# Attention and a routed feed-forward layer: block numbers loaded eight at a time, the bias ahead of the product, three operand buffers, region ends zeroed earlier

### What does this kernel compute?

```python
x = x + attention(layernorm(x), qw, kw, vw, ow)
t = layernorm(x)
logits = t @ Wg + bg
score, idx = top_k(logits, 2);  score = softmax(score)
h = einsum('td,edf->etf', t, W1) + b1[:, None, :]
a = where(even_expert, gelu(h), silu(h))
y = einsum('etf,efd->etd', a, W2) + b2[:, None, :]
x = x + einsum('te,etd->td', comb(idx, score), y)
```

### What was edited?

The table is laid out in columns of which the late part begins at a multiple of 8. Each engine loads its block numbers in chunks of up to 8 (blocks 0 to 7, 8 to 15, 16, 17 to 24, 25 to 32, 33 to 38), where it first needs one of them. VectorE does `add_b1` of a beat ahead of the `multiply` of the block before, ScalarE `tanh` ahead of `gelu`. `h_s` and `a_s` get three buffers instead of two, `down` and what follows it come a beat later, and `y_s` has 8 buffers instead of 4. SyncE zeroes the region ends after it has issued block 14. In `combine`, ScalarE weighs the second result, and VectorE adds it in one instruction per batch.

```diff
-WRITES = 4
+WRITES = 8
+RING_A = 3
+CHUNK = 8
+LATE_AT = -(-EARLY_BLOCKS // CHUNK) * CHUNK
+AT_END = LATE_AT + LATE_BLOCKS
...
-        def load_table(engine, first, end):
+        column = lambda s: s if s < EARLY_BLOCKS else s - EARLY_BLOCKS + LATE_AT
+        def load_table(engine, s):
+            first = column(s)
+            end = min(first + CHUNK, EARLY_BLOCKS if s < EARLY_BLOCKS else AT_END)
...
+        def starts_chunk(s):
+            return 0 <= s < ALL_BLOCKS and column(s) % CHUNK == 0
...
SyncE
-            at = load_table(mybir.EngineType.SP, 0, EARLY_BLOCKS)
-            for s in range(EARLY_BLOCKS):
+            for s in range(ALL_BLOCKS):
+                if starts_chunk(s):
+                    sp.wait_ge(table_ready, tables_for(s))
+                    at.update(load_table(mybir.EngineType.SP, s))
...
                 load_block(s, at[s])
-            sp.wait_ge(ends_ready, 1)
...
-            at = load_table(mybir.EngineType.SP, EARLY_BLOCKS, ALL_BLOCKS)
...
+                if s == EARLY_BLOCKS - 3:
+                    sp.wait_ge(ends_ready, 1)
...
+                    for e in range(EXPERTS):
+                        sp.dma_start(x_rows[bass.ds(rows[e], P)], zeros[:, :]).then_inc(ends_zeroed, 16)
TensorE
-                if beat - 2 == EARLY_BLOCKS:
-                    pe.wait_ge(table_ready, BATCHES - 1)
-                    at.update(load_table(mybir.EngineType.PE, EARLY_BLOCKS, ALL_BLOCKS))
...
-                if 0 <= beat - 2 < ALL_BLOCKS:
-                    down(beat - 2, at[beat - 2])
+                if starts_chunk(beat - 3):
+                    pe.wait_ge(table_ready, tables_for(beat - 3))
+                    at.update(load_table(mybir.EngineType.PE, beat - 3))
+                if 0 <= beat - 3 < ALL_BLOCKS:
+                    down(beat - 3, at[beat - 3])
ScalarE
+                if 0 <= beat < ALL_BLOCKS:
+                    tanh(beat)
...
                 if 0 <= beat - 1:
                     gelu(beat - 1, at[beat - 1])
-                if 0 <= beat < ALL_BLOCKS:
-                    tanh(beat)
+            for b in range(BATCHES):
+                act.wait_ge(y_loaded[b], 16)
+                for t in range(TILES):
+                    last = nc.scalar.activation(y_f[:, b, t, P:], y_f[:, b, t, P:], ACT.Copy, scale=shares[:, b, 1, t:t + 1])
+                last.then_inc(weighed, 1)
VectorE
-                if 0 <= beat - 1 < ALL_BLOCKS:
-                    multiply(beat - 1)
-                if 0 <= beat - 3 < ALL_BLOCKS:
-                    save_y(beat - 3, at[beat - 3])
+                if starts_chunk(beat):
+                    dve.wait_ge(table_ready, tables_for(beat))
+                    at.update(load_table(mybir.EngineType.DVE, beat))
...
                 if 0 <= beat < ALL_BLOCKS:
                     add_b1(beat, at[beat])
                     address(beat)
+                if 0 <= beat - 1 < ALL_BLOCKS:
+                    multiply(beat - 1)
+                if 0 <= beat - 4 < ALL_BLOCKS:
+                    save_y(beat - 4, at[beat - 4])
...
combine
+                dve.wait_ge(weighed, b + 1)
+                nc.vector.tensor_tensor(xs[:, b], xs[:, b], y_f[:, b, :, P:], ALU.add).then_inc(out_ready, 1)
```

More of the change, by code:

```diff
@@ L208, in build @@
         x2n_t = sb("x2n_t", [P, SEQ])
-        first_s = sb("first_s", [P, 2, SEQ], F32R)
         gate_f = sb("gate_f", [P, 8, TILES, EXPERTS])
@@ L249, in build @@
         block_f = sb("block_f", [P, LATE_BLOCKS])
-        table = sb("table", [P, ALL_BLOCKS], I32)
+        table = sb("table", [P, AT_END], I32)
         unused = sb("unused", [P, LATE_BLOCKS])
@@ L258, in build @@
         xt_s = sb("xt_s", [P, 2, P])
-        h_s = sb("h_s", [P, 2, FF])
+        h_s = sb("h_s", [P, RING_A, FF])
         t_s = sb("t_s", [P, 2, FF])
-        a_s = sb("a_s", [P, 2, 2, FF])
+        a_s = sb("a_s", [P, RING_A, 2, FF])
         scale_s = sb("scale_s", [P, ALL_BLOCKS])
         y_s = sb("y_s", [P, WRITES, P])
-        to_s = sb("to_s", [P, 2 * STAGED], I32)
+        to_s = sb("to_s", [P, 2 * WRITES], I32)
         y_f = p_t[:, 0, 0:BATCHES * CHOICES * SEQ].rearrange("p (b t d) -> p b t d", b=BATCHES, t=TILES)
@@ L272, in build @@
         ps_first = [banks[:, 6], banks[:, RING]]
-        first_hi = [first_s[:, 0], first_s[:, 1]]
+        first_hi = [h_s[:, 0].bitcast(F32R), h_s[:, 1].bitcast(F32R)]
         ps_h, ps_xt, ps_y = banks[:, 0:2], banks[:, 2:4], banks[:, 4:6]
@@ L311, in build @@
         y_loaded = [sem(f"y_loaded_{b}") for b in range(BATCHES)]
+        weighed = sem("weighed")
         out_ready, out_stored = sem("out_ready"), sem("out_stored")
@@ L326, in load_table, with tables_for @@
                 skip_runtime_bounds_check_because="the table holds blocks counted on the chip, all within x_rows")
-            return dict(zip(range(first, end), values))
+            return dict(zip(range(s, s + end - first), values))
+        def starts_chunk(s):
+            return 0 <= s < ALL_BLOCKS and column(s) % CHUNK == 0
+        def tables_for(s):
+            return BATCHES - 1 if s >= EARLY_BLOCKS else BATCHES - 2
         expert_of = lambda block: block // REGION
@@ L415, in spread_done @@
                 sp.wait_ge(rows_spread[b], 16 * CHOICES * TILES)
-            sp.wait_ge(table_ready, BATCHES - 2)
-            at = load_table(mybir.EngineType.SP, 0, EARLY_BLOCKS)
-            for s in range(EARLY_BLOCKS):
+            at = {}
+            for s in range(ALL_BLOCKS):
+                if starts_chunk(s):
+                    sp.wait_ge(table_ready, tables_for(s))
+                    at.update(load_table(mybir.EngineType.SP, s))
                 if s == 0:
@@ L424, in _ @@
                     spread_done(BATCHES - 2)
+                if s == EARLY_BLOCKS:
+                    spread_done(BATCHES - 1)
+                    sp.wait_ge(ends_zeroed, 16 * EXPERTS)
                 load_block(s, at[s])
-            sp.wait_ge(ends_ready, 1)
[L427 to L433, removed]
-            at = load_table(mybir.EngineType.SP, EARLY_BLOCKS, ALL_BLOCKS)
[L435 to L438, removed]
+                if s == EARLY_BLOCKS - 3:
+                    sp.wait_ge(ends_ready, 1)
+                    _, rows = nc.values_load_multi_w_load_instructions(
+                        ends[0:1, :], engines=(mybir.EngineType.SP,), min_val=0, max_val=(EXPERTS * REGION - 1) * P,
+                        skip_runtime_bounds_check_because="a region's start and the tokens counted in it, at most TOKENS")
+                    sp.wait_ge(zero_ready, 1)
+                    for e in range(EXPERTS):
+                        sp.dma_start(x_rows[bass.ds(rows[e], P)], zeros[:, :]).then_inc(ends_zeroed, 16)
             for s in range(ALL_BLOCKS - WRITES, ALL_BLOCKS):
@@ L590, in down @@
                 for f in range(FT):
-                    last = nc.tensor.matmul(ps_y[:, s % 2, 0:P], a_s[:, s % 2, 0, f * P:(f + 1) * P],
+                    last = nc.tensor.matmul(ps_y[:, s % 2, 0:P], a_s[:, s % RING_A, 0, f * P:(f + 1) * P],
                                             w2_s[:, bass.ds(expert_of(at), 1), f].rearrange("p a d -> p (a d)"),
@@ L598, in _ @@
                 attention(*event)
-            pe.wait_ge(table_ready, BATCHES - 2)
-            at = load_table(mybir.EngineType.PE, 0, EARLY_BLOCKS)
-            for beat in range(-1, ALL_BLOCKS + 2):
+            at = {}
+            for beat in range(-1, ALL_BLOCKS + 3):
                 for event in TAIL.get(beat, ()):
@@ L692, in tanh @@
                     act.wait_ge(multiplied, s - 1)
-                nc.scalar.activation(t_s[:, s % 2], h_s[:, s % 2], ACT.Tanh, scale=0.5).then_inc(tanh_ready, 1)
+                nc.scalar.activation(t_s[:, s % 2], h_s[:, s % RING_A], ACT.Tanh, scale=0.5).then_inc(tanh_ready, 1)
             def gelu(s, at):
                 act.wait_ge(multiplied, s + 1)
-                nc.scalar.activation(a_s[:, s % 2, bass.ds(expert_of(at) % 2, 1)].rearrange("p a f -> p (a f)"),
-                                     h_s[:, s % 2], ACT.Gelu).then_inc(gelu_ready, 1)
+                nc.scalar.activation(a_s[:, s % RING_A, bass.ds(expert_of(at) % 2, 1)].rearrange("p a f -> p (a f)"),
+                                     h_s[:, s % RING_A], ACT.Gelu).then_inc(gelu_ready, 1)
             for event in MAIN:
                 attention(*event)
-            act.wait_ge(table_ready, BATCHES - 2)
-            at = load_table(mybir.EngineType.Activation, 0, EARLY_BLOCKS)
+            at = {}
             for beat in range(-1, ALL_BLOCKS + 1):
@@ L709, in _ @@
                     save_xt(beat + 1)
-                if beat - 1 == EARLY_BLOCKS:
-                    act.wait_ge(table_ready, BATCHES - 1)
-                    at.update(load_table(mybir.EngineType.Activation, EARLY_BLOCKS, ALL_BLOCKS))
+                if 0 <= beat < ALL_BLOCKS:
+                    tanh(beat)
+                if starts_chunk(beat - 1):
+                    act.wait_ge(table_ready, tables_for(beat - 1))
```

(55 more changed lines are left out.)

### What did one profiled run look like?

How to read it: one execution, slowest core, us unless ns; L and a number is a source line. 1 busy time by engine, 2 the same in 40 slices (tenths; PEclk the granted TensorE clock), 3 DMA queues, 4 the chain that set the end, 5 groups by cost and what they waited for, 6 DMA issues and landing times.

```text
span 359.3 us, 6811 instructions
## 1 busy us (share of the span) xinstructions
PE 273.9 (76%) x1871; PEld 190.6 (53%) x1871; DVE 257.2 (72%) x1011; ACT 180.7 (50%) x361; POOL 140.9 (39%) x188
## 2 busy tenths in 40 slices
PE   0269986999999998999699847899654379999600
PEld 0125644556566544665355413798654379898500
DVE  4869985688888977889978561888850337777536
ACT  1040674576866767667477731565441146666300
POOL 6900132122223365243652465157761224444410
PEclk9996997899999999999999987999986859999855
DMA  5154266033651237411200006355544326555065
GB/s 140 65 152 127 53 197 174 1 84 85 196 141 37 66 102 221 111 31 39 75 24 1 4 15 190 95 151 155 152 142 117 97 82 147 165 165 156 25 198 153
DMA packets 35989, 38.93 MB, mean 108 GB/s; under 512 B 6084, under 2 KB 23110, under 8 KB 35952
## 3 DMA queue, kind: packets, MB, share of 16 engines
q1 hardware_dynamic: 33680, 34.27, 34.1%
q0 software_dynamic: 2272, 4.22, 3.5%
HBM read 25.74 MB, written 13.06 MB: 108 GB/s over the span
## 4 chain that ended last, share of the span: by engine, by line
PE 38%; DVE 28%; issue 13%; DMA 7%; ACT 6%; SPq 5%; DVEq 2%; POOL 0%; ACTq 0%; POOLq 0%
PE banks L471 9%; PE banks L501 8%; DVE scratch L800 7%; PE banks L488 6%; DVE h_s L1005 5%; PE banks L580 3%; ACT t_s L693 3%; DVE xs L1044 2%; PE banks L591 2%; DVE first_w L810 2%; PE banks L511 2%; DMA w_s<-W 2%; PE banks L529 2%; PE banks L522 2%; DVE y_s L1023 2%
## 5 line engine op out<-in xcount | busy, mean ns | idle before, releaser
L800 DVE CUSTOM_DVE_ANT_0 scratch<-banks,causal 128x128 bf16<-128x128 f32 (+3 forms) x256 | 113.2, 486 | 18.1 <-PE banks L471 17.6
L645 ACT ACTIVATE p_t<-banks 128x512 f32<-128x512 f32 (+1 forms) x176 | 91.2, 559 | 48.1 <-PE banks L488 46.2
L471 PE MATMUL banks<-k_stack,q_stack 128*128 128x256 f32 (+2 forms) x256 | 86.9, 389 | 10.6 <-DVE row_max L800 7.0
L1154 POOL TENSOR_SCALAR_AFFINE_SELECT p_t<-p_t 128x512 f32<-128x512 f32 x64 | 41.3, 653 | 105.8 <-ACT p_t L645 105.7
L488 PE MATMUL banks<-q_stack,k_stack 128*128 128x512 f32 (+1 forms) x176 | 67.1, 388 | 3.4 <-DMA q_stack<-neg_max 3.2
L471 PEld LDWEIGHTS banks<-k_stack,q_stack 128*128 128x128 f32 x256 | 46.0, 199 | 43.1 <-DVE row_max L800 24.2
L1135 POOL DMA_INDIRECT y_rows<-y_s,to_s x39 | 38.6, 990 | 58.2 <-DVE y_s L1023 56.0
L591 PE MATMUL banks<-w_s,a_s 128*128 x312 | 46.3, 295 | 11.9 <-ACT a_s L698 10.0
L501 PE MATMUL banks<-p_t,v_ones 128*32 128x128 f32 (+3 forms) x512 | 49.4, 463 | 7.1 <-issue 6.8
L591 PEld LDWEIGHTS banks<-w_s,a_s 128*128 128x128 f32 x312 | 41.0, 205 | 14.5 <-issue 14.2
L1015 DVE SCALAR_TENSOR_TENSOR a_s<-t_s,h_s 128x512 f32<-128x512 f32 x39 | 27.0, 691 | 26.5 <-ACT t_s L693 21.2
(11 more groups left out here) (143 smaller groups left out, 276.8 us busy)
## 6 DMA issues: line engine op xcount, KB each, us to landing
w_s<-W SPq DMA_DIRECT2D x47, 256.0 KB, 3.2
k_stack<-k_planes SPq DMA_DIRECT2D x15, 256.0 KB
q_stack<-q_planes SPq DMA_DIRECT2D x60, 48.0 KB
x_s<-x_rows SPq DMA_DIRECT2D x39, 64.5 KB, 1.9
q_planes<-q_hi SPq DMA_DIRECT2D x8, 256.0 KB, 2.9
k_planes<-k_hi SPq DMA_DIRECT2D x8, 256.0 KB, 3.6
p_t<-y_rows SPq DMA_DIRECT2D x4, 512.0 KB, 5.5
q_planes<-q_lo SPq DMA_DIRECT2D x4, 256.0 KB, 3.1
```

Source lines behind the costliest of these rows:

```text
L471: last = nc.tensor.matmul(ps_scores[:, unit % RING, 2 * P * at:2 * P * at + width], q_stack[:, n % GROUPS, r, t * P:(t + 1) * P], k_stack[ ...
L645: nc.scalar.activation(p_t[:, n % 2, at:at + size], ps_shifted[:, unit % RING, 0:size], ACT.Exp, scale=SCALE).then_inc(exp_done, 1)
L800: nc.vector.tensor_tensor_reduce(out=scratch[:, count % 4, 0:width], in0=ps_scores[:, unit % RING, 2 * P * at:2 * P * at + width], in1=cau ...
L1154: nc.gpsimd.affine_select(out=diag, in_=diag, compare_op=ALU.is_ge, fill=0.0, base=0, pattern=[[0, R], [1, P]], channel_multiplier=-1)\
```

### What were the times without the change?

| What | Before |
|---|---|
| median of 3 runs | 358.49 us |
| profiled execution: its time / its span | 361.04 / 359.3 us |
| busy in the span: PE, DVE, ACT, POOL | 76%, 72%, 50%, 39% |
| 235 to 245 us: PE busy, DVE busy, granted clock | 9.37 us, 8.38 us, 1.00 |
| 265 to 275 us: the same | 3.49 us, 2.92 us, 0.67 |
| 285 to 295 us: the same | 5.50 us, 3.17 us, 0.51 |
| 325 to 335 us: the same | 9.60 us, 6.86 us, 1.00 |
| VectorE's combine (L1044), 32 instructions | first starts at 347.58, last ends near 356.6 us |

### Did it help?

The edit saved 4.4% of the run time.

The changed kernel takes 344.08 us (four runs, 340.84 to 347.30) beside 358.60 us for the kernel before (four runs on the same chip). By the medians that is 14.5 us, where 23 us were forecast. The ratio is 0.956, with a 95% interval of 0.950 to 0.961.

What follows compares the result with a forecast made beforehand. The bias ring (2.24 us a block) and serial loads bound the kernel; 20.5 us saved over blocks 12 to 38 plus small terms made 23 us, so 336 us, range 328 to 345 us.

Steps and rivals of the forecast that it cites:

- the three loads: Between early and late blocks, 22-number loads on SyncE (4.75 us), VectorE (4.32 us), TensorE (4.99 us), one after another.
- the 0.8 us that it set for a chunk: Estimated TensorE stop per load of eight numbers, under half of what 22 numbers cost.
- TensorE's 1.90 us should bind: Blocks 12 to 38: TensorE alone sets the pace; at about 1.95 us a block, 26 blocks take 51 us.
- the ring: Bias, Tanh, product, bias across successive blocks, giving a bias every 2.24 us; the new order was to break it.
- The terms added back: Added to the 51 us of blocks 12 to 38: 3.5 us for chunk loads and 3 us for zeroing, giving 57 us.
- The zeroing: Zeroing DMAs now delay the loads of blocks 15 and 16: 3 us added.
- The chunk loads: Loads of eight numbers still stop TensorE over the 26 blocks: 3.5 us added.
- The small terms: Outside blocks 12 to 38: about 1 us each from early beats, first load and combine, less 0.5 us of drain.
- The first block: Shorter load ahead of the first block: perhaps 1 us gained.
- The beats from block 0 to 12: Beats before block 12, filled by VectorE's attention work: perhaps 1 us gained.
- one more beat: Drain at the end grows by one beat: 0.5 us lost.
- The rival: Eight-number loads stay dear, stop four engines; weights cannot arrive every 2 us, old beat stays: about 362 us; slower, chance 0.02.

Runs made afterwards that it cites:

- the table part alone: Kernel before with only aligned late columns, loads of up to eight where used, and earlier zeroing: 345.81 us beside 357.70 us, ratio 0.973.
- the rest alone: Changed kernel with loads, columns and zeroing as before; new order, three buffers, eight y buffers and combine stay: 358.51 us beside 357.70 us, ratio 1.006.

### Why was the prediction right in its direction, and what it got wrong?

**The main cause of the gain is where the late block numbers lie in the table.** In the kernel before, 22 numbers from column 17 took 4.75 us on SyncE, 4.95 us on VectorE and 5.56 us on TensorE, and the chain of waits had these three one behind the other around the first late blocks. With the late numbers moved to column 24, and nothing else changed, the same loads took 1.78, 1.83 and 2.09 us and the kernel took 347.83 us beside 357.70 us (ratio 0.971, interval 0.955 to 0.988). With the late numbers at column 18 SyncE's load stayed at 4.75 us, at column 20 it took 1.82 us; the kernel took 356.74 and 345.90 us, in one execution each. The prediction saw the three loads as the cost to be removed, and that was right; it took the chunks of eight, and their spreading over the beats, to be what removes it, and gave the column no part. That the change also moved the late numbers to column 24 was luck, as far as the forecast goes: the 0.8 us that it set for a chunk had no reason behind it other than being under half of the old load, and at the old price of 0.216 us a number eight would take 1.7 us, by estimate. No run has short chunks at dear columns, so what chunks alone would have brought isn't shown. The measured 344.08 us lie only 0.9 us under the upper end of the forecast range of 328 to 345 us.

**The parts of the change.** With columns, chunks and earlier zeroing alone, the kernel took 345.81 us (ratio 0.973, 0.962 to 0.984); with only the new order, buffers and combine 358.51 us (1.006, 1.001 to 1.011); with all of it 344.08 us (0.956, 0.950 to 0.961). So chunks and earlier zeroing add about 2 us to the column by medians, and the rest adds about 1.7 us once the loads are short; both are within the spread of the runs and their sizes stay open.

**The step that failed: "TensorE's 1.90 us should bind", with a beat of 1.95 us.** The forecast was that the new order breaks the ring in which a bias waited for the product of the block before, so that TensorE alone would set the pace. That ring was indeed broken, as the bias now waits for TensorE's multiplication up, but the beat fell only from 2.25 to 2.16 us (mean of blocks 22 to 33). The new order put `save_y` last on VectorE, and the multiplication down waits for the `save_y` of two blocks back, since its result has two PSUM banks. That loop (up, bias, product, `save_y`, down, up) takes 4.26 us for two beats. The prediction took TensorE's own pace and the ring that it had seen, and not the loops that the new order makes. With a third bank for the result of down, TensorE no longer waited for `save_y` and beats of 1.90 us came in rows, with waits for the weights between them; the 26 blocks from 12 to 38 took 57.6 us in the trace, beside 60.9 us with two banks. In time this is not settled: 341.34 us (337.89 to 344.01) with the third bank overlaps 344.08 us (340.84 to 347.30) without.

**The terms added back.** The zeroing, which now stands ahead of the load of block 15, was put at 3 us; block 14 was biased 5.56 us after block 13 instead of about 2.2 us, so 3.4 us. The chunk loads were put at 3.5 us of stopped TensorE. Each does take 0.3 to 0.8 us on its sequencer, but no pause of TensorE is left to put to them: it has six pauses of 0.2 us ahead of a multiplication down for which the profile shows no cause, only one of them is at the first block of a chunk, and all six end 0.29 to 0.30 us after a `save_y`, as the loop above has it. So this term was too large by about its whole size. The sum thus reads: 26 beats of 2.16 us are 56.0 us instead of 51, the zeroing adds 3.4 us, the chunks about nothing, and one wait for weights ahead of block 34, which the forecast didn't have, 1.1 us. That is 60.5 us beside the 60.9 us measured and the 57 us forecast; the chunk term, 3.5 us too large, hid most of the 5 us by which the beat was missed.

**The small terms.** The first block came 2.8 us earlier, where the shorter load ahead of it was to give about 1 us. From the write of the early block numbers to the first bias it took 10.6 us before and takes 9.2 us now, so 1.4 us go with the shorter load (9.2 to 9.6 us in the three kernels with chunks, 10.6 to 11.8 us in the five that load 17 numbers at once). The other 1.4 us lie ahead of that write and can't be put down to the change: in four kernels with the attention part of before, the write came anywhere from 210.5 to 214.6 us. The beats from block 0 to 12 were to gain 1 us and lost 1.7 us (32.7 to 34.4 us). The third bank left them at 34.4 us, so the loop above isn't their cause. With the table part alone they took 33.4 us, with the rest alone 33.8 us, so both parts seem to share in the loss; how stays open. In combine VectorE's work fell from 9.0 to 7.4 us, from its first start to its last end. But from the last bias to the first instruction of combine it is now 13.6 instead of 11.9 us, where one more beat was put at 0.5 us. The last `save_y` comes no later (5.1 and 5.2 us after the last bias); GpSimd's scatters, 1.28 us from start to start, lag behind the last four `save_y`, and the last scatter starts 1.69 us after its `save_y` has ended instead of 0.28 us. So the end gained nothing (23.6 and 23.8 us behind the last bias).

**The rival.** That chunks of eight would cost as much per number as the old load and stop four engines in turn did not come about: in such a chunk a number costs 0.07 to 0.10 us (0.13 us in the one load of 1.06 us), where it cost 0.216 us before.

### What carries over to other kernels?

When one instruction appears twice in a profile and its price per element differs by more than a factor of two, ask first what differs between the two, here the column at which the source begins, before the work is spread out or hidden; one move in the layout, of 22 numbers from column 17 to 24, brought 9.9 us by itself, where the whole change brought 14.5 us. When a loop is broken by a new order on one engine, go through every buffer ring that the order touches and add up its round: a stage moved to the end of the beat lengthens the loop of whatever waits for its buffer, and TensorE, held back here from 1.90 to 2.13 us a beat, showed nearly no idle time over those beats.

### What did the runs show of the hardware?

A load of 22 int32 numbers from SBUF into an engine's registers takes 4.75 us on SyncE from columns 17 and 18 and 1.78 to 1.82 us from columns 24 and 20, and ScalarE, VectorE and TensorE show the same step (4.9 to 5.6 us against 1.8 to 2.1 us). The Trainium skill's page "Runtime: NRT & Kernel Launch", section "Instruction fetch mechanics", states about 200 ns a register for a TENSOR_LOAD, also in bulk; the loads that this page describes come from HBM. Here, from SBUF, the price lies near that figure at columns 17 and 18 (4.75 us / 22 = 0.216 us) and far below it at columns 20 and 24 (1.78 us / 22 = 0.081 us); the measurement decides.

The count matters too. In the changed kernel six numbers from column 40 took 0.73 to 0.83 us, longer than eight from columns 8, 24 or 32 (0.52 to 0.69 us), on each of the four engines. An estimate that fits SyncE's loads is 0.06 us, plus 0.25 us for every full four numbers, plus 0.21 us for each number left over: 0.27, 0.56, 0.73 and 1.73 us for 1, 8, 6 and 22 numbers, where 0.28, 0.52 to 0.62, 0.73 and 1.78 us were measured, and 4.68 us for 22 taken singly, where 4.75 us were measured at column 17. So a load that takes numbers by fours where its first column allows it, and singly otherwise, would explain both; no run tests what goes on inside the load.

A standstill of TensorE costs more than its own length. In the kernel before, the granted clock was 0.50 for the 4.5 us behind the 5 us in which TensorE waited for its own load:

```profile
284.50:289.50 5.00, 0.01 (x2) 0.04 (x1) 1.00 (x4) 1.03 (x2) 0.98 (x1) 0.50 0.50 160
289.50:294.00 4.50, 4.50 (x21) 4.50 (x22) 2.22 (x5) 1.94 (x5) 0.98 (x1) 0.50 0.09 24
```

The columns are the stretch, its length, the busy times of PE, PEld, DVE, ACT and POOL with the number of instructions, the granted clock, the DMA share and GB/s. In the second stretch TensorE is busy throughout, at the level of 1.2 GHz, and its multiplications up and down take 1.73 and 1.71 us from start to start instead of 0.89 us.
